# Gelu evaluated twice, context loaded in halves, theta products merged, and work moved between engines in a four-layer cross-attention kernel

### Which function is being tuned?

```python
# layer 1: 1x1 convolutions, products without softmax
g_x = conv1x1(g_w, g_b, ctx).T; phi_x = conv1x1(phi_w, phi_b, ctx)
theta_x = conv1x1(theta_w, theta_b, x).T
y = ((theta_x @ phi_x) / N) @ g_x
x = bn_gamma * (conv1x1(w_w, w_b, y.T) - bn_mean) * rsqrt(bn_var + eps) + bn_beta + x
# end of layer 2 (first MLP): exact Gelu; end of layer 3 (second MLP): tanh Gelu
h = layernorm(x) * scale + offset
x = x + gelu(h @ w1 + b1) @ w2 + b2            # 256 -> 1024 -> 256
# layer 3: masked self-attention, then cross-attention, 16 heads of 16
scores = q @ k.T / 4 * mask - 10000 * (1 - mask)
x = x + softmax(scores) @ v @ w_out + b_out
```

### Which lines change?

In `setup` the context comes in two transfers, and the transposes go by halves of the sequences. The theta product takes four sequences in one matmul, and its bias columns get a bank of their own. The late parameters are turned behind the first scores and copied behind the first round of maxima. In `feed_forward` ScalarE evaluates Gelu twice, once into the high part and once in full; the copies of the second weights go from ScalarE to GpSimd, the second half's split comes two tiles earlier, and the bias additions wait for tile 14. In layer 3 the copies of the cross weights go from GpSimd to ScalarE, and the first bias additions go by pairs of sequences.

```diff
 # setup, TensorE
-            pe.wait_ge(ctx_in, 16)
-            for c in range(KC):
-                for half in range(NHALF):
-                    n = c * NHALF + half
+            for half in range(NHALF):
+                pe.wait_ge(ctx_in[half], 16)
+                for c in range(KC):
+                    n = half * KC + c
...
-            for pair in range(B // 2):
-                if pair == 0:
-                    pe.wait_ge(nl_in, 16 * 4)
-                pe.wait_ge(pt_down, pair // 2 + 1)
-                wait(pe, qt_down, pair - 1)
-                for k in range(2):
-                    out = env.bank[4 + pair % 2][:, k * (P + 1):(k + 1) * (P + 1)]
-                    b = 2 * pair + k
-                    pe.matmul(out[:, 0:P], theta_w[:, :], pT[:, b, :], start=True, stop=True)
-                    mm = pe.matmul(out[:, P:P + 1], pT[:, b, :], theta_b[:, 0:1], start=True, stop=True)
-                mm.then_inc(qt_up, 1)
+            pe.wait_ge(nl_in, 16 * 4)
+            for half in range(NHALF):
+                own = slice(half * 4, half * 4 + 4)
+                pe.wait_ge(pt_down, half + 1)
+                pe.matmul(env.bank[4 + half][:, :], theta_w[:, :], pT[:, own, :].rearrange("p b n -> p (b n)"),
+                          start=True, stop=True).then_inc(qt_up, 1)
+            for b in range(B):
+                mm = pe.matmul(env.bank[1][:, b:b + 1], pT[:, b, :], theta_b[:, 0:1], start=True, stop=True)
+            mm.then_inc(qt_up, 1)
 # setup, ScalarE (its evictions of the theta products follow the same order)
-            act.dma_start(ctx_tok[:, :, :], a["ctx_2048"].rearrange("b s d -> s b d")).then_inc(ctx_in, 16)
+            for half in range(NHALF):
+                own = slice(half * 4, half * 4 + 4)
+                act.dma_start(ctx_tok[:, own, :], a["ctx_2048"][own].rearrange("b s d -> s b d")).then_inc(ctx_in[half], 16)
 # short_head_attention, TensorE and VectorE
             before.pe_all(pe)
+            scores(0)
             if late:
                 late.pe_turn(pe)
-            scores(0)
...
-            if late:
-                late.dve_copy(dve)
             dve.wait_ge(env.mask_in, 16)
...
                         mask_and_max(4 * r + j)
+                if r == 0 and late:
+                    late.dve_copy(dve)
 # feed_forward, GpSimd, ScalarE, VectorE
             for f in range(FC):
+                pool.tensor_copy(w2_hi[:, f, :], w2[:, f, :]).then_inc(w2_hi_done, 1)
                 pool.wait_ge(w2_hi_done, f + 1)
...
             pool.wait_ge(norm.normed, 4)
+            pool.wait_ge(lo_done, NJ - 2)
...
-                if j < FC:
-                    act.activation(w2_hi[:, j, :], w2[:, j, :], ACT.Copy).then_inc(w2_hi_done, 1)
                 act.wait_ge(up, j + 1)
+                act.activation(act_hi[:, j // FC, f, :], env.bank[j % 4][:, :], func, bias=b1[:, f:f + 1])
                 wait(act, lo_done, j - 1)
                 act.activation(act_full[:, j % 2, :], env.bank[j % 4][:, :], func, bias=b1[:, f:f + 1])\
                     .then_inc(acted, 1)
...
-                dve.tensor_copy(act_hi[:, half, f, :], act_full[:, j % 2, :]).then_inc(hi_done, 1)
-                dve.wait_ge(hi_done, j + 1)
                 dve.tensor_tensor(act_lo[:, half, f, :], act_full[:, j % 2, :],
                                   f32_view(act_hi[:, half, f, :]), ALU.subtract).then_inc(lo_done, 1)
-                if j in (AHEAD, AHEAD + 2):
-                    norm.dve_split(dve, 1, [(j - AHEAD) // 2])
+                if j in (AHEAD - 1, AHEAD):
+                    norm.dve_split(dve, 1, [j - AHEAD + 1])
 # layer3_attentions, GpSimd and ScalarE
             def cross_weights(k):
-                pool.tensor_copy(hi[1][k][:, :, :], raw[1][k]).then_inc(cross_hi, 1)
                 pool.wait_ge(cross_hi, k + 1)
...
-                if r == 2:
-                    whole_bias()
-                    add_bias(0, 4, 0)
...
-                if r < 3:
-                    cross_weights(r)
+                if 1 <= r < 4:
+                    cross_weights(r - 1)
...
+                if r == 1:
+                    whole_bias()
+                if r in (1, 2):
+                    add_bias(*seqs(r - 1), 0)
...
+                if s in (3, 7, 11):
+                    k = s // 4
+                    act.activation(hi[1][k][:, :, :], raw[1][k], ACT.Copy).then_inc(cross_hi, 1)
 # layer3_attentions, VectorE
-                dve.wait_ge(bias_added, 1 if r < 4 else r // 2)
+                dve.wait_ge(bias_added, r // 2 + 1)
```

More of the change, by code:

```diff
@@ L184, in setup @@
         rows_in = env.sem("rows_in")
-        ctx_in = env.sem("ctx_in")
+        ctx_in = [env.sem("ctx_in_first"), env.sem("ctx_in_second")]
         nl_w_in = env.sem("nl_w_in")
@@ L308, in _ @@
             for n in range(KC * NHALF):
-                c, half = divmod(n, NHALF)
+                half, c = divmod(n, KC)
                 act.wait_ge(ctx_up, n + 1)
@@ L326, in _ @@
                                scale=1.0 / N1).then_inc(pt_down, 1)
[L327 to L331, removed]
+            for half in range(NHALF):
+                act.wait_ge(qt_up, half + 1)
+                act.activation(env.qT1[:, half * 4:half * 4 + 4, 0:P],
+                               env.bank[4 + half][:, :].rearrange("p (b n) -> p b n", n=P), ACT.Copy)
+            act.wait_ge(qt_up, NHALF + 1)
+            act.activation(env.qT1[:, :, P], env.bank[1][:, 0:B], ACT.Copy).then_inc(qt_down, 1)
         @block.vector
@@ L360, in _ @@
                 .then_inc(bn, 1)
-            dve.wait_ge(qt_down, B // 2)
+            dve.wait_ge(qt_down, 1)
             dve.wait_ge(bn, 3)
@@ L1737, in feed_forward @@
         up, acted = env.sem(name + "_up"), env.sem(name + "_acted")
-        hi_done, lo_done = env.sem(name + "_hi"), env.sem(name + "_lo")
+        lo_done = env.sem(name + "_lo")
         out_up, added = env.sem(name + "_out_up"), env.sem(name + "_added")
```

### What does the profiler show before the change?

How to read it: one execution, slowest core, us unless ns; L and a number is a source line. 1 busy time by engine, 2 the same in 40 slices (tenths; PEclk the granted TensorE clock), 3 DMA queues, 4 the chain that set the end, 5 groups by cost and what they waited for, 6 DMA issues and landing times. The chain is left out here.

```text
span 1009.6 us, 22159 instructions
## 1 busy us (share of the span) xinstructions
PE 935.8 (93%) x7153; PEld 791.7 (78%) x7153; DVE 673.6 (67%) x2252; ACT 523.3 (52%) x1503; POOL 404.6 (40%) x469
## 2 busy tenths in 40 slices
PE   5989988999999999998999999999789889999788
PEld 5746667898989999877989999998568767776568
DVE  3277778556665566575566656657794899999692
ACT  2457755554445554435555454554341668888540
POOL 2188855211332133212023312300370897887570
PEclk9889999999999999999999999999899899999899
DMA  3340003001110011000111000000220000000001
GB/s 118 79 141 2 2 2 105 8 30 39 43 42 10 31 42 42 11 32 12 32 43 43 24 18 10 0 0 1 99 92 1 1 1 2 2 2 2 1 1 43
DMA packets 30582, 30.51 MB, mean 30 GB/s; under 512 B 2955, under 2 KB 29478, under 8 KB 30502
## 3 DMA queue, kind: packets, MB, share of 16 engines
q1 hardware_dynamic: 29158, 28.34, 9.1%
q10 hardware_dynamic: 1344, 1.15, 0.4%
HBM read 28.43 MB, written 1.05 MB: 29 GB/s over the span
## 5 line engine op out<-in xcount | busy, mean ns | idle before, releaser
L1558 ACT ACTIVATE la_probs<-bank,la_nmax 128x129 f32<-128x129 f32 x256 | 92.1, 365 | 225.1 <-DVE la_nmax L1645 225.1
L1655 DVE COPY la_probsT<-bank 128x256 f32<-128x256 f32 x128 | 53.9, 421 | 160.7 <-PE bank L1437 160.7
L1313 POOL CAST la_wo_hi<-la_wo_raw 128x512 fp32r<-128x512 f32 x16 | 9.8, 615 | 321.5 <-PE bank L89 321.3
L87 PE MATMUL bank<-la_wo_hi,la_o_lo 128*128 128x256 f32 x256 | 82.7, 323 | 1.2 <-DVE x L1676 1.2
L1450 PE MATMUL bank<-la_probsT,la_v 128*128 128x128 f32 x512 | 79.4, 278 | 3.2 <-DVE la_o_lo L1671 2.6
L1663 DVE TENSOR_SCALAR la_probs_n<-la_probs,la_rinv 128x129 f32<-128x129 f32 x256 | 78.0, 347 | 4.5
L1415 PE MATMUL bank<-la_kT,la_qT 128*128 128x130 f32 x512 | 79.2, 277 | 1.9 <-ACT la_qT L1541 1.0
L87 PE MATMUL bank<-la_w_hi,ctx_lo 128*128 128x256 f32 x256 | 72.5, 283 | 1.1 <-ACT la_v L1549 1.1
L1415 PEld LDWEIGHTS bank<-la_kT,la_qT 128*128 128x128 f32 x512 | 68.0, 190 | 6.5 <-issue 6.2
L1450 PEld LDWEIGHTS bank<-la_probsT,la_v 128*128 128x128 f32 x512 | 67.0, 191 | 7.2 <-issue 7.0
L88 PE MATMUL bank<-la_w_lo,ctx_hi 128*128 128x256 f32 x256 | 72.2, 282 | 0.0
(11 more groups left out here) (317 smaller groups left out, 2923.2 us busy)
## 6 DMA issues: line engine op xcount, KB each, us to landing
la_w_raw<-in_L_xattn_wq SPq DMA_DIRECT2D x16, 256.0 KB, 2.9
la_w_raw<-in_L_xattn_wk SPq DMA_DIRECT2D x16, 256.0 KB, 3.2
la_w_raw<-in_L_xattn_wv SPq DMA_DIRECT2D x16, 256.0 KB, 3.6
la_wo_raw<-in_L_xattn_wo SPq DMA_DIRECT2D x16, 256.0 KB, 2.7
L_xattn_w_fc<-in_L_xattn_w_fc SPq DMA_DIRECT2D x2, 1024.0 KB, 14.5
L_xattn_w<-in_L_xattn_w SPq DMA_DIRECT2D x2, 1024.0 KB, 9.5
ctx_tok<-in_ctx ACTq DMA_DIRECT2D x1, 1024.0 KB, 8.1
x<-in_x SPq DMA_DIRECT2D x1, 1024.0 KB, 7.3
```

Of the source, the lines that this page charges most:

```text
L87: pe.matmul(out, ll, rh, start=start and k == 0, stop=False)
L1558: ins = act.activation(probs[:, b % 2, h, 0:S + 1], SB[b % 2][:, h * T:h * T + S + 1], ACT.Exp, bias=nmax[:, b % 2, h:h + 1], accum_out=de ...
L1655: dve.tensor_copy(probsT[:, (b - LT) % 2, :], TB[:, 0:2 * S]).then_inc(turned_out, 1)
```

### How long did it take before?

| what | value |
|---|---|
| median of 3 runs | 1011.92 us (1011.62 to 1013.49) |
| the profiled execution: time, span | 1011.39 us, 1009.6 us |
| busy: TensorE, VectorE, ScalarE, GpSimd | 935.8, 673.6, 523.3, 404.6 us |
| 740 to 755 us (first MLP): TensorE, VectorE busy | 12.12, 14.72 of 15 us |
| 780 to 800 us (layer 3 begins): TensorE, GpSimd busy | 14.41, 16.17 of 20 us |
| 948 to 976 us (second MLP begins): TensorE, VectorE busy; granted clock | 21.45, 23.53 of 28 us; 0.82 |

### What did the forecast say?

TensorE was taken to set the pace except where another engine makes it wait. The terms 10.7 + 1.6 + 1.0 + 0.7 + 0.5 sum to 14.5 us, of which 14 were taken: 998 us, range 994.5 to 1003.

### Faster or slower?

Faster: a run takes 1.1% less time than it did.

| | before | after |
|---|---|---|
| median | 1012.7 us (1011.62 to 1016.14) | 1002.76 us (1000.35 to 1004.12) |
| ratio, 95% interval | | 0.989 [0.986, 0.992] |
| span of the profiled execution | 1009.6 us | 1002.4 us |
| busy: TensorE, VectorE, ScalarE, GpSimd | 935.8, 673.6, 523.3, 404.6 us | 938.4, 653.4, 538.1, 414.3 us |

The ratio stands for 11.1 us less, between 8 and 14 us. One caution for reading what follows: TensorE has stretches at the lower of its two clock levels (a granted clock of 0.50 and not 1.00), and they fall elsewhere in each execution, so a stage of unchanged code varies by up to some microseconds from trace to trace (the old code of layer 3 took 168.2 to 172.7 us in five executions).

The account below looks back on a forecast made before the run.

Parts of the forecast that it names:

- The MLPs: Both MLPs' up-products: without VectorE's casts and with an earlier split, TensorE's wait vanishes, saving 5.5 and 5.2 us, together 10.7 us.
- the slow passes behind it: Up-products behind TensorE's 3.70 us wait: nine passes run 0.43 us apart instead of 0.235, costing 1.8 us more.
- The rival, doubled Gelu setting the pace at 2.1 us a tile: Both MLPs: ScalarE, held by subtractions and bias additions, costs 0.7 us more for 32 tiles, giving 1020 us; chance slower 0.02.
- Context in two transfers and wide theta products: Setup: turning half the context under the second transfer saves 1.6 us, theta products for four sequences at once 1.0 us.
- The theta term: Setup, theta products from 22.36 to 26.31 us: four sequences at once instead of 128 columns per weight load save 1.0 us.
- Late parameters: Behind the first scores: frees VectorE about 0.7 us sooner, of a 3.7 us wait of TensorE there.
- Layer 3: Last attentions, VectorE over 90% busy: three casts moved off GpSimd, 1.9 us in all, give 0.5 us at most.
- the terms outside the MLPs: Setup, first scores and last attentions: context 1.6, theta products 1.0, late parameters 0.7 and moved casts 0.5 us.

### Why was the prediction right in the main and missed at the edges?

The main cause of the measured outcome is that the high part of Gelu left VectorE in the two MLPs. With the MLP edits alone the kernel took 0.987 of the time before [0.984, 0.991]; all edits together took 0.989 [0.986, 0.992], 1002.76 against 1012.7 us. In the traces the up-products (the first of the two products in an MLP) fell from 30.95 and 31.38 us to 25.62 and 25.54 us in the two MLPs, 11.2 us together. The MLP edits ran together, but the other two do not lighten VectorE's load: with the copies of the second weights moved to GpSimd and the bias additions put later, its low parts in the second MLP took 922 ns each against 921 ns before, and what went are 16 casts of 718 ns. ScalarE, which lost those copies, was no limit before: it was busy 13.5 of 31.4 us there.

- **The MLPs: 10.7 us forecast, 10.9 to 11.2 us in the traces, right in size and mechanism.** TensorE's stand of 3.5 and 3.7 us before the second half of each MLP went, and with it the slow passes behind it (forecast at 1.8 us; by the starts in the trace before they cost 1.65 us, as not all of them were 0.43 us apart). VectorE's load and not the order of its work was the limit: with only the split moved two tiles earlier the kernel took 0.999 of the time [0.997, 1.002], and TensorE's single wait of 3.7 us in the second MLP became five waits with 4.3 us together. While the second MLP made its up-products VectorE was busy 29.4 of 31.4 us before and 19.6 of 25.5 us after; ScalarE went from 13.5 to 20.7 us, still below TensorE's 25.2 us.
- **The rival, doubled Gelu setting the pace at 2.1 us a tile, did not happen.** The feared pace rested on ScalarE being held by VectorE's subtractions and by bias additions. Two evaluations took 0.69 us each and started 0.6 us apart, and tiles followed every 1.4 us, the time of TensorE's six passes.
- **Context in two transfers and wide theta products: 2.6 us forecast, about 1.9 us in the trace of the setup alone.** That kernel turned x at 25.78 us and not at 27.64 us, and took 0.997 of the time [0.995, 0.999]. The first transposes started 1.6 us earlier, as forecast. The theta term was mis-sized: 1.0 us forecast, and the products went from 3.95 to 3.66 us (22.36 to 26.31 us before, 22.66 to 26.32 us after). Of these 0.3 us most is the clock, which fell at the end of the old products (granted 0.64 over 25.5 to 26.3 us); two other executions of the old setup without that fall took 3.73 us, so the merging gave about 0.1 us on TensorE and another 0.2 us came behind it (x is turned 1.1 and not 1.3 us after the last product). The eight products did become shorter, from about 2.4 us to 1.8 us for the two wide ones, but the eight bias columns, each done within 0.15 us between the old products, take 1.84 us now that they stand in a row. In the profiled execution of the whole change the earlier start was not to be seen, because the 32 products of context and weights there took 6.54 us instead of 4.92 us; a kernel with the old setup showed 6.44 us too, so where the slow passes fall is chance and no effect of the new setup.
- **Late parameters (bias and scale vectors turned on TensorE and copied on VectorE) behind the first scores of layer 0: 0.7 us forecast, 0.3 to 0.5 us shown.** The step that failed is that VectorE's copies held the first maxima. Before the change VectorE had finished them and waited 0.96 us for the scores; what left the path is TensorE's transposes of those rows, which stood 0.34 us ahead of the scores at full clock and 0.54 us at half clock. They were not changed alone, but executions at the same clock can be compared: from the first matmul behind the projections to the scores of the second round took 6.38 us in the old order (with only the setup changed) and 5.84 us in the new (the whole change) at half clock, and where the first scores ran at full clock 5.23 us (only the MLPs changed) and 4.89 us (all but layer 3 changed).
- **Layer 3: 0.5 us gain forecast, a loss of 1.3 us in the traces.** The forecast looked at the casts and passed over the order on GpSimd: the layer runs in rounds of masks, shifts and maxima, the summed bias and its first addition now stand ahead of the shifts of round 2, and VectorE waits 2.2 us for the first shift. With only these put back the wait went, the layer's third addition came at 62.3 instead of 63.6 us after its first product (one execution of each, alike up to that wait), and the kernel took 0.985 of the time before [0.983, 0.987]. That the whole kernel is faster for it is likely and not settled, as this interval and that of the whole change overlap. What the casts' move to ScalarE gives by itself stays open: in the same series the kernel with layer 3 as before took 1002.58 us and the one with the casts moved and the bias order kept 999.7 us, but the intervals (0.984 to 0.989 and 0.983 to 0.987) overlap. With the layer's edits alone the kernel took 1.001 of the time before [0.999, 1.004]. Most of the layer's further loss in the trace, 173.1 against 169.7 us, is half-clock stretches: the unchanged layer took 168.2 to 172.7 us in five executions.

By the traces the sum is 11.2 + 1.9 - 1.3 and 0.3 to 0.5, so 12.1 to 12.3 us. The ratio's interval stands for 8 to 14 us. The forecast of 998 us lay 4.8 us below the median, and its range, 994.5 to 1003 us, held the median near the upper edge: the terms outside the MLPs, forecast at 3.8 us together, come to about 1 us in the traces. The rest of the 4.8 us is not traced to a term; the four executions of each kernel spread over about 4 us.

The Trainium skill (TensorE: Matmul & The Clock Gate, "Architectural detail: the array is 16× 32×32, not 1× 128×128") says that the instruction queues of ScalarE and VectorE are strictly first in, first out, and GpSimd's too for each of its Q7 cores. This case agrees: GpSimd began the shift at 808.73 us, behind the bias work that had started at 804.97 us, though VectorE's masks, four in 2.48 us, came from 805.36 us on.

### What carries over to other kernels?

Ask first whether the engine behind a wait is late by the order of its work or by its load: busy time over the stretch answers it (29.4 of 31.4 us is load), and moving work to an engine with 18 us idle there gave what reordering alone could not. When work is moved within an in-order queue, look at what now stands behind it: a bias addition put a round earlier cost 1.3 us, and no trace shows a gain from the casts taken off that queue. Judge a change of one or two microseconds by a stretch in which two executions run alike, not by the length of a stage.

### What did the runs show of the hardware?

How long TensorE runs slow at the beginning differs between executions of the same code. With the old setup the same 32 passes (products of context and weights) took 4.92 us in one execution and 6.44 us in another, and with the new one 4.92 and 6.54 us. The whole change, where they are slow, by the view of that line (least, median and greatest duration in ns):
```profile
L269 PE MATMUL bank<-pg_wT,ctx_tok x32: 275/421/580, 12.1 to 18.4; 128*128 128x128 f32 x32
```
and the kernel with only the setup changed, where they are not:
```profile
L269 PE MATMUL bank<-pg_wT,ctx_tok x32: 274/276/378, 12.1 to 16.7; 128*128 128x128 f32 x32
```
The granted clock reads 1.00 for this stretch in both. Yet in the kernel before passes of the same shape take 421 ns in the median where x is turned and the clock reads 0.50 (27.6 to 31.0 us), and 273 ns where later rows are turned and it reads 1.00 (at 163 us). So at the very start of a trace the passes' durations tell the level and the clock column does not. The Trainium skill (TensorE: Matmul & The Clock Gate, "What's actually happening") puts it that "the default state is throttled, and activity releases the throttle"; the runs agree in that the passes behind the 3.7 us wait of the kernel before were slow, up to 0.43 us apart against 0.235 us ahead of the wait.
